# Turning the last attention step's softmax tiles on TensorE, and moving the routing stages and the weight splits

## What was changed

Five things are edited.

1. In the last step (31), tiles 0 to 2 are no longer split on POOL and turned by DMA. PE turns all four (`turn_last(LAST_STEP, t)`), tiles 0 and 2 into `K_BANK`, tiles 1 and 3 into `TURN_BANK`; ACT runs `last_high` and DVE `last_low` four times. Tiles 2 and 3 wait until `last_low` of the tile two before has emptied the bank. PE's `up(0)` and `up(1)`, which stood between `attend(30)` and `attend(31)`, stand behind `attend(31)`.
2. The first half's routing stages move to later steps: `root2(0)` from step 21 to 22, `normalise_turned(0)` from the end of 21 to the start of 24, `refine(0, 1)` 21 to 22, `residual(0)` 22 to 24, the second `moments` 23 to 26, `root2(1)` 24 to 27, `refine(1, 1)` 24 to 27, `expert_input(0)` 25 to 29, `turn_input(0)` 25 to 29, `evac_xf(0)` 26 to 30; the turn of the centroids 21 to 25; `fill_selector(0)` 23 to 25.
3. On POOL, `split_shared` comes ahead of `xf_low(0)`.
4. `refine(2, 3)`, `residual(1)` and `refine(3, 3)` come behind parts 3, 4 and 5 of the weights, instead of 1, 2 and 3.
5. The second half's stages in the experts' loop move: `normalise_turned(1)` n = 4 to 8, `fill_selector(3)` 8 to 11, `moments` 9 to 12, `expert_input(1)` 14 to 17, `turn_input(1)` 16 to 18, `evac_xf(1)` 17 to 19, `xf_high(1)` 18 to 20, `affinities(1)` 20 to 21, `sigmoid(1)` 22 to 23, `find`, `gates`, `gate_parts`, `take_gates` and `turn_gates` one later each.

```diff
+        def turns_made(i, t):
+            return i + 1 if i < LAST_STEP else LAST_STEP + t + 1
+        def turn_bank(i, t):
+            return K_BANK if i == LAST_STEP and t % 2 == 0 else TURN_BANK
...
             for i in range(STEPS):
-                for t in range(DMA_TILES):
+                for t in range(DMA_TILES if i < LAST_STEP else 0):
                     turn_p(i, t)
...
-            for i in range(STEPS):
+            for i in range(LAST_STEP):
                 for t in range(DMA_TILES):
                     split(i, t)
-                if i == FIRST + 5:
+                if i == FIRST + 6:
                     pool.wait_ge(s_std2, 1)
                     refine(0, 1)
-                if i == FIRST + 6:
+                if i == FIRST + 8:
                     residual(0)
-                if i == FIRST + 8:
+                if i == FIRST + 11:
                     pool.wait_ge(s_std2, 2)
                     refine(1, 1)
...
+            split_shared()
             xf_low(0)
             pool.wait_ge(s_k, STEPS)
             pool.wait_ge(s_q, STEPS // 2)
-            split_shared()
...
-                if part == 1:
+                if part == 3:
                     pool.wait_ge(s_var2, 3)
                     refine(2, 3)
-                if part == 2:
+                if part == 4:
                     residual(1)
-                if part == 3:
+                if part == 5:
                     pool.wait_ge(s_var2, 4)
                     refine(3, 3)
...
-                if i == FIRST + 5:
+                if i == FIRST + 6:
                     root2(0)
                 if i == FIRST + 8:
+                    normalise_turned(0)
+                if i == FIRST + 11:
                     root2(1)
-                if i == FIRST + 9:
+                if i == FIRST + 13:
                     expert_input(0)
...
-            last_high(STEPS - 1)
+            for t in range(TILES):
+                last_high(LAST_STEP, t)
             sigmoid(0)
...
-                if n == 14:
+                if n == 17:
                     expert_input(1)
...
-            def turn_last(i):
+            def turn_last(i, t=LAST_TILE):
-                pe.wait_ge(s_exp, (i + 1) * TILES)
-                if i:
+                pe.wait_ge(s_exp, i * TILES + t + 1)
+                if i == LAST_STEP and t == 0:
+                    pe.wait_ge(s_klo, STEPS)
+                elif i == LAST_STEP and t > 1:
+                    pe.wait_ge(s_lastTlo, turns_made(i, t - 2))
+                elif i:
                     pe.wait_ge(s_lastTlo, i)
...
-                if i == FIRST + 7:
+                if i == FIRST + 10:
                     dve.wait_ge(s_added, 1)
                     moments(x1_of(0), 4)
                     variance(4)
             invert(STEPS - 1)
-            last_low(STEPS - 1)
+            for t in range(TILES):
+                last_low(LAST_STEP, t)
+            normalise_out(STEPS - 2)
             bias_affinity(0)
-            normalise_out(STEPS - 2)
             find(0)
```

More of the change, by code:

```diff
@@ L556, in shift_range, with last_high @@
                     .then_inc(s_bias, 1)
-            def last_high(i):
-                act.wait_ge(s_lastT, i + 1)
+            def last_high(i, t=LAST_TILE):
+                act.wait_ge(s_lastT, turns_made(i, t))
                 if i >= 2:
                     act.wait_ge(s_av, i - 1)
-                act.activation(pT[:, i % 2, LAST_TILE % 2, 0:KT, LAST_TILE // 2, :],
-                               ps[:, TURN_BANK, :].rearrange("p (j c) -> p j c", j=KT), ACT.Copy).then_inc(s_lastThi, 1)
+                act.activation(pT[:, i % 2, t % 2, 0:KT, t // 2, :],
+                               ps[:, turn_bank(i, t), :].rearrange("p (j c) -> p j c", j=KT), ACT.Copy).then_inc(s_lastThi, 1)
             def k_high(i):
@@ L680, in _ @@
                 exp(i, 3)
-                if i == FIRST + 5:
-                    normalise_turned(0)
-                if i in (FIRST + 7, FIRST + 12):
+                if i in (FIRST + 9, FIRST + 12):
                     fill_selector((i - FIRST) // 12)
-            last_high(STEPS - 1)
+            for t in range(TILES):
+                last_high(LAST_STEP, t)
             sigmoid(0)
@@ L729, in _ @@
                     fill_selector(2)
[L730 removed]
+                if n == 8:
                     normalise_turned(1)
[L732 removed]
+                if n == 11:
                     fill_selector(3)
[L734 removed]
+                if n == 17:
                     expert_input(1)
[L736 removed]
+                if n == 19:
                     evac_xf(1)
[L738 removed]
+                if n == 20:
                     xf_high(1)
[L740 removed]
+                if n == 23:
                     sigmoid(1)
@@ L850, in attend @@
                 half, pair, b = step(i)
-                for t in range(DMA_TILES):
+                for t in range(DMA_TILES if i < LAST_STEP else 0):
                     pe.wait_ge(s_turned[t], 16 * (i + 1))
-                pe.wait_ge(s_lastTlo, i + 1)
+                pe.wait_ge(s_lastTlo, turns_made(i, LAST_TILE))
                 terms = [(j, v, p) for v, p in ((0, 0), (0, 1), (1, 0)) for j in range(KT)]
@@ L1018, in _ @@
                     scores(i, 1)
-                if i <= STEPS:
+                if i < STEPS:
                     turn_last(i - 1)
+                elif i == STEPS:
+                    for t in range(TILES):
+                        turn_last(LAST_STEP, t)
                 if i >= 2:
@@ L1055, in _ @@
                     up(n + LEAD)
-                if n == 16:
+                if n == 18:
                     turn_input(1)
-                if n == 20:
+                if n == 21:
                     affinities(1)
-                if n == 27:
+                if n == 28:
                     turn_gates(1)
@@ L1392, in _ @@
                     start_root(12)
-                if n == 21:
+                if n == 22:
                     bias_affinity(1)
-                if n == 22:
+                if n == 23:
                     find(1)
-                if n == 24:
+                if n == 25:
                     gates(1)
-                if n == 25:
+                if n == 26:
                     gate_parts(1)
-                if n == 28:
+                if n == 29:
                     take_gates(1)
```

47 lines of the change are left out of this document (19 added, 28 removed).

## The computation

```
ln  = layer_norm(layernorm(x)) * g_l + b_l ;  xn = layer_norm(ctx) * g_x + b_x
q   = ln @ Wq * 64**-0.5 ;  k, v = split(concat([xn, ln], 1) @ Wkv)
out = softmax(q @ k.T) @ v  @ Wout                 # per head
x   = x + (layer_norm(out) * g_o + b_o)
xf  = layernorm(x)
aff = xf @ centroids.T ;  idx = top_k(aff + expert_biases, 8)
cw  = sigmoid(aff[idx]) / (sum + 1e-8), scattered over 64 experts
y   = silu(xf @ Ws_up) @ Ws_down + sum_e cw[:, e] * (silu(xf @ W_up[e]) @ W_down[e])
x   = x + y
```

## The kernel as it stood

| | |
|---|---|
| median of 3 runs | 421.93 us (421.08 to 426.06) |
| profiled execution | 421.76 us; its span 420.0 us |
| busy share of the span | PE 85%, DVE 73%, ACT 68%, POOL 57%, PE's weight loads 57% |
| mean granted TensorE clock | 0.957 |
| end of the attention loop, experts | the last `attend` starts at 284.62 us, the experts' `spread` at 290.62 us |

### Profiler output for the unedited kernel

The page is one execution under the profiler, slowest core; times in us unless marked ns, Lnnn a source line. Parts: engine busy times, 40 slices in busy tenths (PEclk is TensorE's granted clock), DMA queues, the critical chain, the costliest instruction groups (busy, mean ns, idle before and its releaser), DMA issues.

```text
span 420.0 us, 7548 instructions
## 1 busy us (share of the span) xinstructions
PE 357.4 (85%) x2369; PEld 240.6 (57%) x2369; DVE 305.2 (73%) x750; ACT 287.6 (68%) x636; POOL 238.1 (57%) x297
## 2 busy tenths in 40 slices
PE   0279687999999999998599799968594998999995
PEld 0157354666666666675356466635363675677773
DVE  2989676787787787788375777746766498887874
ACT  3468776877877777878575979654464677777672
POOL 4236314888888886876696588893676970000000
PEclk9999889999999999999889899999878899999999
DMA  8400211899898989889668477750000000000000
GB/s 246 123 0 1 46 31 25 154 139 180 142 178 123 184 132 148 137 158 134 130 103 154 83 118 126 142 86 0 2 0 1 0 2 1 2 25 1 0 2 25
DMA packets 121127, 34.44 MB, mean 82 GB/s; under 512 B 110976, under 2 KB 120704, under 8 KB 121088
## 3 DMA queue, kind: packets, MB, share of 16 engines
q1 hardware_dynamic: 120656, 32.39, 44.5%
q10 hardware_dynamic: 432, 1.57, 1.2%
HBM read 8.26 MB, written 0.52 MB: 21 GB/s over the span
## 4 chain that ended last, share of the span: by engine, by line
PE 46%; POOL 16%; DVE 13%; DMA 10%; issue 8%; ACT 6%; SPq 1%; POOLq 0%; DVEq 0%; ACTq 0%
DMA pT<-p 8%; PE ps L814 7%; PE ps L752 6%; PE ps L858 5%; POOL p L385 5%; PE ps L754 5%; PE ps L753 5%; POOL p L383 4%; PE ps L990 3%; PE ps L970 3%; DVE v L1233 3%; PE ps L992 3%; PE ps L991 3%; PE ps L895 2%; PE ps L872 2%
## 5 line engine op out<-in xcount | busy, mean ns | idle before, releaser
L385 POOL TENSOR_TENSOR p<-prob,p 128x512 f16<-128x512 f32 x96 | 111.6, 1163 | 7.7
L1190 DVE CUSTOM_DVE_ANT_0 sc<-ps,mask_add 128x512 f32<-128x512 f32 x128 | 83.3, 688 | 34.5 <-PE ps L814 34.2
L547 ACT ACTIVATE prob<-sc,p_bias 128x512 f32<-128x512 f32 x128 | 91.5, 716 | 3.3 <-POOL p L385 1.4
L383 POOL CAST p<-prob 128x512 f16<-128x512 f32 x96 | 58.5, 610 | 58.4 <-ACT prob L547 42.4
L700 ACT ACTIVATE h<-ps 128x512 f32<-128x512 f32 (+1 forms) x66 | 39.4, 596 | 38.8 <-PE ps L754 38.6
L1364 DVE TENSOR_TENSOR h<-h,ps 128x512 f32<-128x512 f32 x64 | 43.8, 684 | 24.9 <-PE ps L970 24.5
L1371 DVE TENSOR_TENSOR h_lo<-h,h_hi 128x512 fp32r<-128x512 f32 (+1 forms) x66 | 49.6, 752 | 3.2 <-ACT h_hi L713 3.0
L752 PE MATMUL ps<-xf_hi,wu_hi 128*128 128x512 f32 x64 | 37.9, 592 | 12.1 <-POOL wu_lo L461 12.1
L858 PE MATMUL ps<-pT,v 128*64 128x256 f16 x768 | 48.1, 275 | 0.0
L713 ACT ACTIVATE h_hi<-h 128x512 fp32r<-128x512 f32 (+1 forms) x66 | 41.3, 626 | 9.8 <-DVE h L1364 9.4
L555 ACT ACTIVATE p_bias<-neg_max,ln_range 128x2 f32<-128x2 f32 x64 | 18.5, 290 | 39.9 <-DVE neg_max L1190 39.9
(11 more groups left out here) (187 smaller groups left out, 761.2 us busy)
## 6 DMA issues: line engine op xcount, KB each, us to landing
wup_s<-in_L_ffn_W_up SPq DMA_DIRECT2D x8, 256.0 KB, 3.5
wdn_s<-in_L_ffn_W_down SPq DMA_DIRECT2D x8, 256.0 KB, 3.7
pT<-p SPq DMA_TRANSPOSE x96, 3.2
wkv_s<-in_L_xattn_Wkv ACTq DMA_DIRECT2D x2, 512.0 KB, 5.8
x_in<-in_x SPq DMA_DIRECT2D x2, 256.0 KB, 7.2
tok<-in_ctx SPq DMA_DIRECT2D x4, 128.0 KB, 8.0
wq_s<-in_L_xattn_Wq ACTq DMA_DIRECT2D x1, 512.0 KB, 8.1
wo_s<-in_L_xattn_Wout SPq DMA_DIRECT2D x1, 512.0 KB, 5.3
```

The source lines that it names most:

```text
L383: pool.tensor_copy(p16[:, t, 0, :], prob[:, t, :]).then_inc(s_phi, 1)
L385: pool.tensor_tensor(p16[:, t, 1, :], prob[:, t, :], p16[:, t, 0, :], ALU.subtract).then_inc(s_plo, 1)
L547: act.activation(prob[:, t, :], sc[:, t, :], ACT.Exp, bias=p_bias[:, t:t + 1], scale=-1.0, accum_out=p_sum[:, i % 2, t:t + 1]).then_inc(s_ ...
L1190: return dve.tensor_tensor_reduce(sc[:, t, :], ps[:, score_bank(i, t), :], mask_add[:, step(i)[2], :], -SCALE, -LEAST, ALU.add, ALU.min, n ...
```

## Forecast, written ahead of the run

PE sets the attention pace at 6.26 us a step, with slack in three later stretches. Attention 8.8, last step 1.8 and weights 14.9, less 3.5 for preparation, give 22.0 us off 421.76: 399.8 us, range 391.5 to 407.5.

## Timing with the edit

Run time went down by 5.7%.

The changed kernel takes 398.15 us, the median of 4 runs (395.9 to 399.48), beside 421.5 us (419.98 to 426.06) for the kernel before: the ratio is 0.943, with a 95% interval of 0.935 to 0.950. The forecast was 399.8 us.

A forecast was written before the change was run, and what follows sets the result against it.

The forecast's parts named there:

- The weights: First `spread` to `up(18)` in the experts: both PE waits for up weights and the slow clock go, gaining 14.9 us.
- The attention steps: `attend(20)` to `attend(29)`: both ACT waits for POOL go, 13.3 us removed and 4.5 returned, net gain 8.8 us.
- (a): Attention steps 22 and 27: each `root2` on ACT returns 1.5 us, together 3.0, between 0 and 6.0.
- (b): Attention, second half: POOL has almost nothing to spare; waits for slow transposes return 1.5 us, between 0 and 1.5.
- Rival A: Everything hides: PE's lead covers `root2` and POOL keeps up; gain 30.2 us, to 391.6 us; chance 0.20.
- The last step: `attend(29)` to the first `spread`: PE's turns replace POOL's splits and DMA transposes, gaining 1.8 us, between 0 and 3.
- rival B: POOL and DVE slow each other in attention, at the junction and in the experts' preparation; 407.1 us; chance 0.15.
- the junction: Last step to the experts' first `spread`: gain 1.8 us in the forecast, 1 in rival B.
- The second half's preparation: Experts' loop: POOL's late chain makes ACT wait before `xh` and the second sigmoid, returning 3.5 us, between 0 and 7.
- Rival D: Slower: four hand-overs between POOL and ACT or DVE in the experts each stop PE 7.5 us; 426 us; chance 0.02.
- Rival C: Only weights and last step help, because the moved attention stages collide as before; gain 13.2, 408.6 us; chance 0.08.

The follow-up runs named there:

- kernel 3: Weights' parts ahead of the refinements and the second half's stages later (items 4 and 5) alone, on the kernel before: 410.84 us, ratio 0.975.
- kernel 1: The first half's routing stages alone moved (item 2), on the kernel before: 411.01 us, ratio 0.975.
- light queue: Changed kernel with expert-weight loads behind every second step from 2 to 16 and five loads of constants issued by ACT instead of SP: 400.39 us, ratio 0.948.
- kernel 12: Changed kernel with the light queue, POOL's pause for the gates inside part 2 of the weights, and early gates: 398.99 us, ratio 0.944.
- light queue without the roots: Changed kernel with the light queue and ACT's two first-half roots as plain copies: 396.96 us, ratio 0.941.
- kernels 4 and 8: Changed kernel with POOL waiting for DVE's gates: before part 2 of the weights (4), 396.78 us; inside part 2, half the gates earlier (8), 396.24 us.
- kernel 7: Changed kernel with item 5 undone, the second half's stages back at their old n: 400.20 us, ratio 0.947.
- kernel 5: Changed kernel with ACT's two first-half reciprocal roots made plain copies, values not the reference's: 398.18 us, ratio 0.941.
- kernel 2: The last step alone changed (item 1), on the kernel before: 419.64 us, ratio 0.996.
- kernel 6: Changed kernel with the first half's two roots started by DVE and refined by three Newton steps on POOL, none on ACT: 400.73 us, ratio 0.949.

## Review

### Why the prediction was right

**The weights** were right in place and size: 14.6 us measured, 14.9 predicted, and alone (kernel 3) 12.5 us from the first `spread` to the end, where the sum has 11.4 with the preparation. The two waits went, and with them the low granted clock (0.87, now 0.97).

**The attention steps** were right in kind: both ACT waits went, and kernel 1 alone took 10.1 us off. The step that was mis-sized is what comes back: 4.5 us predicted, 2.6 measured (2.0 to 3.4 in the five profiles of that code). (a) put 1.5 us on each `root2`, 3.0 for both, by ACT's own slack; (b) put another 1.5 on late transposes. Between `attend(20)` and `(29)` the light queue took 59.06 us and 58.70 (kernel 12), the light queue without the roots 57.20: by one profile each the roots are worth 1.5 to 1.9 there, so (a) was too large. For (b), the same code took 58.96 and 59.04 us in kernels 4 and 8, where POOL waited for no transpose near 203 us, and 59.57, 60.32 and 60.31 in the two profiles of the changed kernel and in kernel 7, where it waited 1.42, 1.35 and 1.46 there: late transposes cost from nothing to some 1.4 us, execution by execution. Whether the two also cover each other, as kernel 5's unchanged total suggests, stays open: its six executions lie between 395.67 and 398.64 us, ten of the changed kernel between 395.9 and 400.87. Part of the 1.9 us by which the gain beat its forecast is scatter as well, since the old code took 69.11 and 69.12 us there in kernels 2 and 3 instead of 70.26. Rival A's claim that PE's lead hides everything failed: POOL has no slack, as (b) said, and kernel 6 shows its price.

**The last step** failed in one term. `attend(31)` came where it was put, and the 1.8 us are there with POOL idle (kernel 2), but the sentence that most of `up(0)` and `up(1)` "lies beside DVE's gates" held those gates at their old length. They took 5.2 us instead of 2.6, because the parts that were pulled ahead run beside them. The mechanism is rival B's, which I had put mainly into the preparation and the attention steps, with 0.8 us at the junction; kernels 2, 3 and 4 place it at the gates. Kernel 3 shows that it is the price of item 4, not of item 1.

**The second half's preparation** was right in sign and wrong in cause: -2.0 us, -3.5 predicted. ACT did not wait for POOL at `xh` (the row at 313.10 has no idle time before it) nor at the sigmoid. What stops PE is DVE's `moments` (1.18 us for `h`), ACT's own 1.64 us of `xh` (0.59), and near the gates 0.84 for `h` and 0.64 for `cw`. Most of the 2.0 us is where the stretch is cut: with item 5 the stages stand behind `up(18)`, and in all ten profiles that have it the way from there to the end takes 93.10 to 93.21 us; with the stages early (kernel 7) it takes 91.80, close to the 91.19 before, and the same stops fall ahead of `up(18)`. In the kernel before they stood there too, among the waits for weights; that those hid them fits, but no run takes it apart.

That the sum came within 1.7 us owes something to errors of both signs: 1.9 too little for attention and 1.5 for the preparation, 2.4 too much for the junction. Rival D's four stops of 7.5 us did not come: even with the takers early (kernel 7) the largest was 2.3 us. Rival C was refuted by kernel 1.

### What to carry to other kernels

When work is pulled ahead on an engine, look at what the other engines do at the time that it lands on, not only at who waits for it: a chain of small dependent instructions at a hand-over doubled in length here. A pause of an engine that idles later is cheap: one wait took 1.5 to 2.4 us off the junction, and 1.4 to 1.9 off the total by the medians. Two delays that are seen in the same steps are not priced from one profile each: take each away alone and both together, and profile the same code more than once, for between the same two points of one code 59.0 to 60.3 us passed here.
